# Units of the sampling loop split by image, and spectral tokens shifted on column tiles

**Profiler page.** How to read it: one execution, slowest core, us unless ns; L and a number is a source line. 1 busy time by engine, 2 the same in 40 slices (tenths; PEclk the granted TensorE clock), 3 DMA queues, 4 the chain that set the end, 5 groups by cost and what they waited for, 6 DMA issues and landing times.

```text
span 316.6 us, 5497 instructions
## 1 busy us (share of the span) xinstructions
PE 282.6 (89%) x2033; PEld 179.8 (57%) x2033; DVE 223.2 (71%) x397; ACT 171.6 (54%) x329; POOL 117.5 (37%) x107
## 2 busy tenths in 40 slices
PE   8997697949789987999999998999799999998996
PEld 8685333313233332433333456786799999756876
DVE  3969796838869996899998434347999145365795
ACT  7553886827588886788884130373183030484401
POOL 5000658636876779689875100013050000000000
PEclk9999887989979997999999999999989997999999
DMA  6633405190004500160000647930000000000001
GB/s 204 169 41 50 79 12 206 21 132 0 3 0 75 79 0 0 34 119 0 3 0 2 219 161 135 136 38 2 2 0 2 0 2 0 3 0 3 0 0 33
DMA packets 42332, 15.54 MB, mean 49 GB/s; under 512 B 39289, under 2 KB 40578, under 8 KB 42050
## 3 DMA queue, kind: packets, MB, share of 16 engines
q1 hardware_dynamic: 42306, 15.20, 23.1%
HBM read 8.24 MB, written 2.49 MB: 34 GB/s over the span
## 4 chain that ended last, share of the span: by engine, by line
PE 53%; DVE 24%; ACT 7%; POOL 6%; issue 6%; DMA 2%; SPq 1%; ACTq 0%; DVEq 0%
PE PS L1347 10%; PE PS L1565 8%; PE PS L1253 6%; DVE prod L774 6%; PE PS L1363 5%; POOL prod L547 4%; PE PS L1411 3%; ACT hat_x L1096 2%; DVE mhat L765 2%; ACT upper L1084 2%; PE PS L1694 2%; DMA rows<-parts 2%; PE PS L1333 2%; PE PS L1425 1%; PE PS L1334 1%
## 5 line engine op out<-in xcount | busy, mean ns | idle before, releaser
L774 DVE TENSOR_TENSOR prod<-PS,hat_x 128x1024 f32<-128x1024 f32 x72 | 87.4, 1215 | 7.4 <-PE PS L1347 6.8
L547 POOL TENSOR_TENSOR prod<-prod 128x512 f32<-128x512 f32 x62 | 78.7, 1273 | 34.7 <-DVE prod L774 34.5
L1347 PE MATMUL PS<-mhat,img 64*128 64x512 f32 (+1 forms) x320 | 84.3, 610 | 4.4 <-DVE prod L774 3.9
L1090 ACT ACTIVATE abs_x<-PS 128x512 f32<-128x512 f32 x72 | 42.9, 596 | 24.7 <-PE PS L1334 22.3
L1253 PE MATMUL PS<-idle 128*128 128x128 f32 x344 | 47.8, 296 | 1.0 <-POOL idle L526 1.0
L1253 PEld LDWEIGHTS PS<-idle 128*128 128x128 f32 x344 | 45.2, 210 | 3.8 <-issue 2.8
L765 DVE SCALAR_TENSOR_TENSOR mhat<-PS,upper 128x256 f32<-128x256 f32 x72 | 30.2, 419 | 17.2 <-ACT upper L1084 16.6
L1347 PEld LDWEIGHTS PS<-mhat,img 64*128 64x128 f32 x320 | 28.7, 197 | 23.6 <-issue 15.7
L1096 ACT ACTIVATE hat_x<-abs_x 128x1024 f32<-128x1024 f32 x36 | 38.2, 1061 | 0.0
L1333 PEld LDWEIGHTS PS<-rows,above 48*128 48x128 bf16 x72 | 6.9, 96 | 51.4 <-issue 46.2
L1333 PE MATMUL PS<-rows,above 48*128 48x256 bf16 x72 | 20.1, 280 | 15.0 <-ACT abs_x L1090 9.3
(11 more groups left out here) (298 smaller groups left out, 442.0 us busy)
## 6 DMA issues: line engine op xcount, KB each, us to landing
taps<-taps_dram SPq DMA_DIRECT2D x16, 120.0 KB, 4.2
cblock<-cblock_dram SPq DMA_DIRECT2D x1, 1585.5 KB, 6.5
mix<-mix_dram SPq DMA_DIRECT2D x1, 1462.0 KB, 7.0
taps_dram<-taps_half SPq DMA_DIRECT2D x4, 256.0 KB, 3.6
taps_dram<-taps_half SPq DMA_DIRECT2D x4, 224.0 KB, 2.4
deform<-deform_dram SPq DMA_DIRECT2D x1, 788.5 KB, 7.1
matrices<-m_plus_dram SPq DMA_DIRECT2D x4, 128.0 KB, 3.4
matrices<-m_minus_dram SPq DMA_DIRECT2D x4, 128.0 KB, 3.5
```

The source lines that it names most:

```text
L547: nc.gpsimd.tensor_tensor(prod[:, q % NPROD, k, :, 0], prod[:, q % NPROD, k, :, 0], prod[:, q % NPROD, k, :, 1], ALU.add).then_inc(both_re ...
L774: V.tensor_tensor(prod[:, q % NPROD, k].rearrange("p h s t -> p h (s t)"), PS[:, S1 + 2 * k:S1 + 2 * k + 2, :], hat_x[:, q % NBUF], ALU.mu ...
L1090: A.activation(abs_x[:, h], PS[:, X_REP, :], ACT.Abs).then_inc(abs_x_ready, 1)
L1347: last = M.matmul(PS[:, S1 + 2 * k + h, c0:c1], img[half, b, k, :], mhat[half, q % NBUF, c0:c1], start=True, stop=True)
```

**Starting point.**

| | us |
|---|---|
| median of 3 runs (314.68 to 317.88) | 317.3 |
| the profiled execution | 318.39 |
| its span | 316.6 |
| busy in the span: PE, DVE, ACT, POOL | 282.6, 223.2, 171.6, 117.5 |
| first and last long stretch of the loop in the chain that ended last | 42.21, 171.78 |
| spectral products (L1565) in that chain | 26.68 |
| 48 records of fillers (L1253, two for each matmul of 128x128 f32) from 220.55 | 5.52 |
| `tA` (L860), one VectorE operation | 0.43 |

**Computes.**

```python
x = x + L0_conv(gn(x))      # deformable convolution: offsets and masks, bilinear samples, 9 points, 8 groups
x = L1_conv(x)              # small convolutions with batch norms and hard swish
t = to_tokens(x)            # 8 images x 256 tokens x 32 channels
t = t + linear_attention(ln_t(t))                  # L2
t = t + spectral(ln_t(t))                          # L2
t = t + softmax_attention(ln_t(t))                 # L3
t = t + top2_of_8_experts(ln_t(t))                 # L3

def ln_t(v): return (v - mean(v)) / sqrt(var(v) + 1e-5)       # over channels
def hard_swish(x): return x * clip(x + 3, 0, 6) / 6
def spectral(u):   # causal convolutions of u with K filters, over the first T, T/2, T/4, T/8 tokens
    for i, frac in enumerate((1, 2, 4, 8)):
        outs[i] = pad(stu(u[:, :T // frac], sigma, phi, M_u[i], M_plus[i], M_minus[i]))
    return sum(outs[i] * weights[i])
```

**Change tried.** Images 2 and 3 are units 2 and 3 of their own, begun at iterations 0 and 4; pairs 4-5 and 6-7 are units 4 and 5, begun at 8 and 17. Within a unit GpSimd masks one iteration earlier and behind its second addition, and x is cast before the masked rows and y. In the spectral stage the tokens are normed once, 64 matmuls on column tiles against the identity put four shifted copies into four PSUM banks, and whole banks are copied to the high and low parts. A product skips the columns ahead of its lag that would read zero tokens, so the last lag of a block of 32 tokens runs on half of its columns. The factor 1/6 of the last hard swish is folded into the epsilon and the copy of the tokens; the denominators of linear attention are both copied by ScalarE; fillers are fewer (24 to 11, 8 to 2, 22 to 16 and 20, 9 to 7). Cut to its core:

```diff
-        UNITS = [(0, slice(0, TH)), (0, slice(TH, NB))] + [(bq, slice(0, NB)) for bq in range(1, BQ)]
+        UNITS = [(bq, ns) for bq in range(2) for ns in (slice(0, TH), slice(TH, NB))] + [(bq, slice(0, NB)) for bq in (2, 3)]
+        UNIT_OF = (0, 1, 2, 3, 4, 4, 5, 5)
...
-        def shifted_half(j, h):
-            t0, t1 = h * P, min((h + 1) * P, T - 4 * j)
-            ch = slice(j * C, (j + 1) * C)
-            src = PS[ch, 2 * h:2 * h + 2, :].rearrange("p k (b t) -> p (k b) t", t=P)
-            return *(u[ch, :, PAD + 4 * j + t0:PAD + 4 * j + t1] for u in (u_hi, u_lo)), src[:, :, 0:t1 - t0]
+        def shifted_images(k, n=1):
+
+            js, src = slice(2 * k, 2 * (k + n)), PS[:, k:k + n, :].rearrange("p k (b t) -> p (k b) t", t=T)
+            return u_hi[:, js, PAD:PAD + T], u_lo[:, js, PAD:PAD + T], src
...
-        SPLIT_AT = {0: 2, 8: 3, 17: 4}
+        SPLIT_AT = {0: 2, 4: 3, 8: 4, 17: 5}
...
-                if begun(q, 2):
-                    masks(SPLIT_AT[q - 2])
-                if begun(q, 3):
-                    my_left(SPLIT_AT[q - 3])
-                if begun(q, 5):
-                    x_lowest(SPLIT_AT[q - 5])
-                add_points(q, 1)
-                if begun(q, 2):
-                    masked_rows(SPLIT_AT[q - 2])
-                if begun(q, 3):
-                    x_left(SPLIT_AT[q - 3])
                 if begun(q, 4):
                     my_lowest(SPLIT_AT[q - 4])
+                add_points(q, 1)
+                if begun(q, 1):
+                    masks(SPLIT_AT[q - 1])
+                    masked_rows(SPLIT_AT[q - 1])
+                if begun(q, 2):
+                    x_left(SPLIT_AT[q - 2])
+                    my_left(SPLIT_AT[q - 2])
+                if begun(q, 3):
+                    x_lowest(SPLIT_AT[q - 3])
...
-            step(hard_swish6(6, hid[:]))
-            V.tensor_scalar(tA[:], hid[:], 1.0 / 6.0, None, ALU.mult).then_inc(conv_ready, 1)
+            hard_swish6(6, hid[:]).then_inc(conv_ready, 1)
...
-            dve.wait_ge(pv2_ps, B // 2)
-            V.tensor_copy(sums[:, 1, T:N], PS[:, DEN2_BANK[1], 0:T]).then_inc(den_read, 1)
...
-                dve.wait_ge(tok_std, b2 + 1)
-                step(V.reciprocal(tok_r[:, halves2[b2]], tok_v[:, halves2[b2]]))
-                for h in range(TH):
-                    n = slice((b2 * TH + h) * BQ, (b2 * TH + h + 1) * BQ)
-                    many = [P, BQ, 4, C]
-                    V.tensor_tensor(tok_4[:, n], by_token(tok_c[:], n).unsqueeze(2).broadcast_to(many),
-                                    tok_r[:, n].unsqueeze(2).unsqueeze(3).broadcast_to(many), ALU.mult).then_inc(tok_normed, 1)
-
+                token_normed(b2, halves2[b2])
             dve.wait_ge(shift_zero, 2)
-            dve.wait_ge(shift_ps, 1)
-            hi, _, src = shifted_half(3, 0)
+            dve.wait_ge(shift_ps, 4)
+            hi, _, src = shifted_images(3)
             V.tensor_copy(hi, src).then_inc(u_hi_v, 1)
-            for h in range(TH):
-                for j in range(4):
-                    hi, lo, src = shifted_half(j, h)
-                    if (h, j) == (0, 3):
-                        dve.wait_ge(u_hi_v, 1)
-                    else:
-                        dve.wait_ge(u_hi_a, 3 * h + j + 1)
-                    V.tensor_tensor(lo, src, hi.bitcast(F32), ALU.subtract).then_inc(u_lo_ready, 1)
+            dve.wait_ge(u_hi_a, 2)
+            dve.wait_ge(u_hi_v, 1)
+            for b2 in range(B2):
+                hi, lo, src = shifted_images(2 * b2, 2)
+                V.tensor_tensor(lo, src, hi.bitcast(F32), ALU.subtract).then_inc(u_lo_ready, 1)
...
+            def x_high(u):
+                act.wait_ge(mxy_ready, 2 if u == 1 else len(MXY))
+                A.activation(part_of(u, 0)[1], x_of(points_of(u)), ACT.Copy).then_inc(high_parts, 1)
+
+            def my_high(u):
                 act.wait_ge(points_ready, u)
-                A.activation(part_of(u, 0)[i], (my_of, x_of)[i](points_of(u)), ACT.Copy).then_inc(high_parts, 1)
-
-            def cast_mid(u, i):
-                act.wait_ge(rest_ready, 2 * u - 1 + i)
-                A.activation(part_of(u, 1)[i], (my_of, x_of)[i](rest[:, UNITS[u][1]]), ACT.Copy).then_inc(mid_parts, 1)
+                A.activation(part_of(u, 0)[0], my_of(points_of(u)), ACT.Copy).then_inc(high_parts, 1)
+
+            def x_mid(u):
+                act.wait_ge(rest_ready, 2 * u - 1)
+                A.activation(part_of(u, 1)[1], x_of(rest[:, UNITS[u][1]]), ACT.Copy).then_inc(mid_parts, 1)
+
+            def my_mid(u):
+                act.wait_ge(rest_ready, 2 * u)
+                A.activation(part_of(u, 1)[0], my_of(rest[:, UNITS[u][1]]), ACT.Copy).then_inc(mid_parts, 1)
...
-                if begun(q, 3):
-                    cast_high(SPLIT_AT[q - 3], 1)
+                if begun(q, 2):
+                    x_high(SPLIT_AT[q - 2])
                 if begun(q, 4):
-                    cast_mid(SPLIT_AT[q - 4], 0)
+                    my_mid(SPLIT_AT[q - 4])
                 if q + AHEAD < NCH:
...
                 if begun(q, 2):
-                    cast_high(SPLIT_AT[q - 2], 0)
-                if begun(q, 4):
-                    cast_mid(SPLIT_AT[q - 4], 1)
+                    my_high(SPLIT_AT[q - 2])
+                if begun(q, 3):
+                    x_mid(SPLIT_AT[q - 3])
...
-                A.activation(sums[:, 0, b2 * T:(b2 + 1) * T], PS[:, NUM2_BANK[b2], 0:T], ACT.Copy).then_inc(num_read, 1)
-                if b2 == 0:
-                    A.activation(sums[:, 1, 0:T], PS[:, DEN2_BANK[0], 0:T], ACT.Copy).then_inc(num_read, 1)
+                for i, bank in enumerate((NUM2_BANK[b2], DEN2_BANK[b2])):
+                    A.activation(sums[:, i, b2 * T:(b2 + 1) * T], PS[:, bank, 0:T], ACT.Copy).then_inc(sums_read, 1)
...
-            for h in range(TH):
-                act.wait_ge(shift_ps, h + 1)
-                for j in range(4 if h else 3):
-                    hi, _, src = shifted_half(j, h)
-                    A.activation(hi, src, ACT.Copy).then_inc(u_hi_a, 1)
+            for k, n in ((0, 2), (2, 1)):
+                act.wait_ge(shift_ps, k + n)
+                hi, _, src = shifted_images(k, n)
+                A.activation(hi, src, ACT.Copy).then_inc(u_hi_a, 1)
...
-            keep_clock(24, 0)
-            for h in range(TH):
-                for b2 in range(B2):
-                    pe.wait_ge(tok_normed, b2 * TH + h + 1)
-                    for bq in range(BQ):
-                        b = B2 * bq + b2
+            keep_clock(11, 0)
+            pe.wait_ge(shift_zero, 2)
+            for k in range(4):
+                last = M.matmul(PS[:, k, :].rearrange("p (b t) -> p b t", t=T)[:, :, 0:12], e_("ident"),
+                                u_hi[:, 0:2, 0:12].bitcast(F32), start=True, stop=True)
+            for b2 in range(B2):
+                pe.wait_ge(tok_normed, b2 + 1)
+                for bq in range(BQ):
+                    k, o = 2 * b2 + bq // 2, bq % 2 * T
+                    for h in range(TH):
                         n = (b2 * TH + h) * BQ + bq
-                        last = M.transpose(PS[:, 2 * h + b // 4, (b % 4) * P:(b % 4 + 1) * P],
-                                           tok_4[:, n].rearrange("t j c -> t (j c)"), e_("ident"))
-                last.then_inc(shift_ps, 1)
-            keep_clock(8)
-
+                        for j in range(4):
+                            w = min(P, T - h * P - 4 * j)
+                            last = M.matmul(PS[j * C:(j + 1) * C, k, o + h * P + 4 * j:o + h * P + 4 * j + w],
+                                            tok_n[0:w, n * C:(n + 1) * C], e_("ident")[0:w, 0:w], start=True, stop=True)
+                    if bq % 2:
+                        last.then_inc(shift_ps, 1)
+            keep_clock(2)
 
             pe.wait_ge(taps_hi_ready, 2)
             base = [sum(SEGS[:i]) // 16 for i in range(NI)]
             for h in range(TH):
-                pe.wait_ge(u_hi_a, 4 * h + 3)
+                pe.wait_ge(u_hi_a, 2)
                 pe.wait_ge(u_hi_v, 1)
                 pe.wait_ge(taps_lo_ready, h + 1)
-                if h == 1:
-                    pe.wait_ge(u_lo_ready, 4 * TH)
                 half_blocks = range(h * NBLOCK // 2, (h + 1) * NBLOCK // 2)
                 for u, ws in ((u_hi, (taps_hi[:], taps_lo)), (u_lo, (taps_hi[:],))):
                     if u is u_lo:
-                        pe.wait_ge(u_lo_ready, 4 * (h + 1))
+                        pe.wait_ge(u_lo_ready, 2)
                     for x in half_blocks:
                         seg, _, s0 = block_tokens(x)
                         t1 = (x + 1) * BLOCK
-                        products = [(w[:, base[seg] + i, :], PAD + s0 - 16 * i) for w in ws for i in range(t1 // 16)]
-                        for i, (w, at) in enumerate(products):
-                            last = M.matmul(PS[:, BLOCK_BANK[x], 0:B * (t1 - s0)], w, u[:, :, at:at + t1 - s0],
```

(92 more changed lines are left out.)

**After the run.** The kernel now needs 5.5% less time.

The changed kernel took 299.36 us (median of 4 runs, 297.92 to 299.87) against 317.59 us for the kernel before (4 runs); the ratio of the fast runs is 0.9447, 95% interval 0.9372 to 0.9522.

A forecast was written before the change was run, and what follows sets the result against it. TensorE and VectorE were taken as busy nearly all the loop, broken by two kinds of wait. Terms 8 + 4.2 - 1.2 + 1 + 0.4 = 12.4 us off 317.3 gave 305 us, range 300 to 310.5.

The forecast's parts named there:

- Two kinds of wait break the loop's rhythm, TensorE's for ScalarE and its wait for rows: Loop: TensorE and VectorE are busy nearly all the time, broken only by these two waits; the loop gains about 8 us.
- Three stalls of ScalarE, taken at their idle time, 7 us: Loop, once per unit: ScalarE waits for GpSimd's masking and TensorE stands 2.32 us; the new order removes all three, 7 us.
- The wait for rows goes because image 2 is a unit of its own: Loop: image 2's transposes start some 5 us earlier as its unit is half as large; 4.5 of 5.3 us gained.
- GpSimd falls behind and gives back 3.5 us: Loop: GpSimd's steps packed more tightly between the additions TensorE needs, and one more unit, cost 3.5 us.
- The strongest way to a slower kernel: TensorE waits 3 us or more for GpSimd in each of four units, narrow products stay slow, clock falls: near 321 us.
- Spectral products 4.2 us earlier, less 1.2 for the clock: Spectral stage: norming once and copying whole starts products near 229, 4.2 us gained; TensorE idle some 2.8 us costs 1.2.
- Half columns in 24 products, 1 us: Spectral products: 24 of 216 get half the columns, at most 1.5 us, taken as 1 us.
- The factor 1/6 folded away, 0.4 us: Folding the sixth away takes one VectorE operation of 0.4 us off the chain.

**Why the prediction was right on the side and too small in size.**

The forecast was 12.4 us off 317.3; measured were 18.2 us. The main cause of the gain is the new order of a unit's steps on GpSimd and ScalarE. The changed kernel took 299.4 us; with the old order put back and all else kept it took 312.0, and with images 2 and 3 put back into one unit and all else kept 300.2. With the order alone in the kernel before, the sampling loop, from VectorE's first product to the first one of its last iteration, took 121.1 us, against 136.4 before and 120.6 with the whole change. With the smaller units alone it took 132.4.

**Two kinds of wait break the loop's rhythm, TensorE's for ScalarE and its wait for rows: right.** Between the two profiled executions the span fell by 19.1 us, 15.7 of them in the loop. Cut by the starts of VectorE's products, the four stretches of the loop that held these waits became 17.4 us shorter, and the rest of it 1.6 us longer.

**Three stalls of ScalarE, taken at their idle time, 7 us: too small.** ScalarE had waited up to 2.9 us for GpSimd's masked rows before it could read x, and TensorE stood 2.3 us each time. The stretches with the stalls became 3.4, 4.5 and 3.6 us shorter, 11.4 together. The missing term is the clock. Behind the first stall the granted clock was 0.55 over 3.8 us. With ten fillers (matmuls whose result nobody reads) at each stall of the kernel before, and ScalarE stalling as before, it was 1.00, and the three stretches were 3.5 us shorter (312.7 us against 317.7 in all). I had priced that fall behind the wait for rows and not behind the stalls. By the Trainium skill, page "TensorE: Matmul & The Clock Gate", section "What's actually happening", the array's clock has two states, 1.2 and 2.4 GHz, set by how busy the engine has lately been. By that rule, the trace agrees: a mean of 0.55 is a stretch nearly all at 1.2 GHz, and work in place of idleness kept it at 2.4. The 0.9 us left over is not taken apart.

**The wait for rows goes because image 2 is a unit of its own: wrong in the cause.** The stretch of the loop with that wait, in which TensorE had stood 4.3 us for the rows of image 2, fell from 9.3 to 3.4 us, 5.9 where I took 4.5. But with the order alone, images 2 and 3 still one unit, it fell to 4.3 us, and with the units alone only to 7.2. The transposes that make the rows were issued 27.2 us behind the first product before, 25.3 with half the unit and the old order, 21.2 with the whole unit and the new order, 19.3 with both. So the iteration in which the last part is made counts for more than its size: moving the steps brought 6.0 us, halving them 1.9. Beside the new order the smaller unit was worth 0.5 us of the loop in one pair of traces and 1.3 in another, which the medians (300.2 and 299.4) don't resolve; with the old order it was worth 4.0.

**GpSimd falls behind and gives back 3.5 us: right, 2.4 measured.** Its steps stand closer together now, TensorE's waits for its additions rose from 0.2 to 2.3 us, and the stretches of the loop between the stalls became 2.4 us longer. It is the order that does it: the two longest of these stretches took 23.6 and 41.5 us before, 24.7 and 42.4 in the changed kernel and with the order alone, 23.6 and 41.4 with the units alone. The strongest way to a slower kernel had this at 3 us or more for each of four units; the longest such wait was 1.1 us.

**Spectral products 4.2 us earlier, less 1.2 for the clock: only 1.0 came.** The gross gain was mis-sized, because I gave the 64 matmuls that shift the tokens no price of their own. Counted from the first turning of linear attention's sums, VectorE was done with the norming 2.8 us earlier; but the shift ended 4.8 us behind the norming, where the 16 turnings of before had ended 1.9 us behind it, and copying whole banks brought 1.2 us. The clock's size was right by luck. TensorE was idle for 1.6 us ahead of the shift and not for 2.8. The shift ran at 0.59 and 0.79, and with 20 fillers ahead of it instead of 11 it took 3.7 us instead of 5.4 and the products started 1.3 us earlier. But the kernel before had a fall there too (0.58 over the four microseconds in which its last turnings ran), so 1.3 us is what a fall costs in the changed kernel, and not a loss against the kernel before, as I had booked it. By the Trainium skill, page "TensorEngine Tiling (Array Packing)", section "Theoretical Speedup", a matmul with a small dimension of at most 32 can gain up to four times. By that figure, the trace agrees: 3.68 us for 64 is 57 ns each, and a filler of the same moving size on the whole array takes 230. It is four times as many matmuls, though, so the gain went into their number.

**Half columns in 24 products, 1 us: 0.5 came.** The products' stretch fell from 26.9 to 26.4 us. TensorE loads the weights of each product anew. In the trace the starts of two loads lie 135 ns apart at products of 288 columns, 118 at 256 columns, and 108 to 111 at the narrow ones of 128. So halving the columns freed 9 to 26 ns of a product and not half of its time. That the loads are what holds a narrow product is read from these distances; no run tests it.

**The factor 1/6 folded away, 0.4 us: right, 0.5 measured** between the loop and the centring of the tokens.

**Missed:** a fall of the clock behind the spectral products, worth 1.4 us. In the kernel before it was 0.51 from 263.0 to 266.5 us, in the changed kernel 1.00 all through. That made 32 small matmuls 0.3 us longer (4.00 against 3.71), and 22 fillers behind them took 6.46 us, until 270.2, while the tokens that TensorE was to turn next were ready at 268.9. At full clock they would have taken some 5.1 us (an estimate, at the 230 ns of a filler) and been done in time. With the 16 fillers of the changed kernel TensorE was idle when the tokens came, 1.1 us earlier. The fall stands in all four traces with the old spectral stage and in none of the four with the new one; which part of the change removes it stays open.

**What to carry to other kernels.**

When an in-order engine waits for another in the middle of a tight loop, move the producer's step an iteration earlier before making the step smaller: here that brought its result 6.0 us earlier, and halving the step 1.9. Price a stall of TensorE by the stretch in which it lies, from one undisturbed iteration to the next, and not by its idle time; here it was 3.4 to 4.5 us for an idle time of 2.3. And count the instructions of what replaces an operation, with a price for each from a row of the same shape. A filler has a price too: count it at the lower clock, and see that it ends before the work that it waits for is there.

**What the runs showed of the hardware.**

Behind each of the three idle times of TensorE of 2.3 us in the kernel before, the granted clock was 0.55 to 0.63 over about four microseconds. It also fell without such an idle time: to 0.51 behind the spectral products, where TensorE's records show no pause from 259.9 us on. In the profiled execution with 20 fillers ahead of the shift the clock was 0.50 from 30 to 36 us, where the same instructions had it at 1.00 in the changed kernel; this moved the rest of the kernel by 2.6 us, so a gain of about 1 us must be read between two points of one trace, not from medians of four runs.
